# Q and K of an attention kernel as two fp32r parts on 32 rows, two heads in the two row halves of the array

## The edit

Q and K become two fp32r parts each, four products of 8 rows, 32 rows in all. Even heads stand on rows 0 to 34 of the array and odd heads on rows 64 to 98, in the maximum pass as in the score pass; the tiles hold two heads less side by side and fp32 in place of bf16. In the maximum pass the three rows of the maximum are zero. In the score pass the two masking matmuls of a pair come after both score matmuls. ScalarE makes the first part and VectorE the second; the third part, GpSimd's, is gone, and GpSimd fills the zero rows. The diff, cut to its core:

```diff
@@ -39,9 +39,12 @@
 CW = 512
 NC = T // CW
 TC = CW // P
-NPART = 3
+NPART = 2
 SK = NPART * NPART * DK
-SKM = SK + NPART
+MPART = 3
+SKM = SK + MPART
+RT = 64
+NU2 = P // RT
 VW = 2 * DK
 E = 8
...
@@ -154,9 +160,9 @@
             return ctx.enter_context(nc.semaphore(name))
 
 
-        qparts = nc.dram_tensor("qparts", [NC, NPART, DK, H, CW], BF16, kind="Internal").ap()
-        kparts = nc.dram_tensor("kparts", [NC, DK, NPART, H, CW], BF16, kind="Internal").ap()
-        mparts = nc.dram_tensor("mparts", [NC, NPART, H, CW], BF16, kind="Internal").ap()
+        qparts = nc.dram_tensor("qparts", [NC, NU2, NPART, DK, H // NU2, CW], F32, kind="Internal").ap()
+        kparts = nc.dram_tensor("kparts", [NC, NU2, DK, NPART, H // NU2, CW], F32, kind="Internal").ap()
+        mparts = nc.dram_tensor("mparts", [NC, MPART, H, CW], F32, kind="Internal").ap()
         attn_raw = nc.dram_tensor("attn_raw", [NG - 1, P, T], F32, kind="Internal").ap()
         recips = nc.dram_tensor("recips", [(NG - 1) * HG, T], F32, kind="Internal").ap()
         slot_x = nc.dram_tensor("slot_x", [MT * P, D], F32, kind="Internal").ap()
...
-        QA = sb("QA", [P, NC, HG, CW], BF16)
-        KA = sb("KA", [P, NC, HG, CW], BF16)
-        QB = sb("QB", [P, NC, HG, CW], BF16)
-        KB = sb("KB", [P, NC, HG, CW], BF16)
+        QA = sb("QA", [P, NC, HG // NU2, CW])
+        KA = sb("KA", [P, NC, HG // NU2, CW])
+        QB = sb("QB", [P, NC, HG // NU2, CW])
+        KB = sb("KB", [P, NC, HG // NU2, CW])
         VA = sb("VA", [P, NT, HG, VW])
...
         junk = sb("junk", [P, 3, CW], BF16)
 
-        QP = W2[:, :].bitcast(BF16)[:, 0:NC * NPART * CW].rearrange("p (c a n) -> p c a n", c=NC, a=NPART)
-        KP = probs[:, :, :, :].rearrange("p b h n -> p (b h n)").bitcast(BF16)[:, 0:NC * NPART * CW].rearrange(
-            "p (c a n) -> p c a n", c=NC, a=NPART)
+        QP = W2[:, :].rearrange("p (c a n) -> p c a n", c=NC, a=NPART)
+        KP = probs[:, :, :, :].rearrange("p b h n -> p (b h n)").rearrange("p (c a n) -> p c a n", c=NC, a=NPART)
         mpart = sb("mpart", [P, HG, NT, NC])
         mfull = sb("mfull", [P, NC, HG * TC])
         mrest = sb("mrest", [P, NC, HG * TC])
-        msplit = sb("msplit", [P, NC, NPART, HG * TC], BF16)
...
@@ -265,6 +269,13 @@
         def group(g):
             return bass.ds(g * HG, HG)
 
+        def pairs(g):
+            return bass.ds(g * (HG // NU2), HG // NU2)
+
+        def strip(h, rows):
+
+            return slice(RT * (h % NU2), RT * (h % NU2) + rows)
+
         block = ctx.enter_context(nc.Block())
 
 
...
@@ -272,24 +283,27 @@
         def _(sp):
             def load_k(dst, g, p, done):
 
-                sp.dma_start(dst[0:SK, p, :, :].rearrange("r h n -> r (h n)"),
-                             kparts[p, :, :, group(g), :].rearrange("k j h n -> (k j) (h n)").unsqueeze(0)
-                             .to_broadcast([NPART, NPART * DK, HG * CW])).then_inc(done, 16)
+                for u in range(NU2):
+                    src = kparts[p, u, :, :, pairs(g), :].rearrange("k a q n -> (k a) (q n)")
+                    sp.dma_start(dst[RT * u:RT * u + SK, p, :, :].rearrange("r q n -> r (q n)"),
+                                 src.unsqueeze(0).to_broadcast([NPART, NPART * DK, HG // NU2 * CW])).then_inc(done, 16)
 
             def load_q(dst, g, p, done):
 
-                sp.dma_start(dst[0:SK, p, :, :].rearrange("r h n -> r (h n)"),
-                             qparts[p, :, :, group(g), :].rearrange("i k h n -> (i k) (h n)").unsqueeze(1)
-                             .to_broadcast([NPART * DK, NPART, HG * CW])).then_inc(done, 16)
+                for u in range(NU2):
+                    src = qparts[p, u, :, :, pairs(g), :].rearrange("b k q n -> (b k) (q n)")
+                    sp.dma_start(dst[RT * u:RT * u + SK, p, :, :].rearrange("r q n -> r (q n)"),
+                                 src.unsqueeze(1).to_broadcast([NPART * DK, NPART, HG // NU2 * CW])).then_inc(done, 16)
 
             def load_m(g, p, done):
 
-                sp.dma_start(QA[SK:SKM, p, :, :].rearrange("a h n -> a (h n)"),
-                             mparts[p, :, group(g), :].rearrange("a h n -> a (h n)")).then_inc(done, 16)
+                for u in range(NU2):
+                    src = mparts[p, :, group(g), :].rearrange("a (q u) n -> a u q n", u=NU2)[:, u, :, :]
+                    sp.dma_start(QA[RT * u + SK:RT * u + SKM, p, :, :], src).then_inc(done, 16)
 
             def store_m(g, s):
                 sp.dma_start(mparts[s, :, group(g), :].rearrange("a h (i n) -> a (h i) n", n=P),
-                             mturn[:, s, :]).then_inc(m_out, 16)
+                             mturn[:, s % MTURNS, :]).then_inc(m_out, 16)
 
             def store_o(g, c):
                 sp.dma_start(attn_raw[bass.ds(g, 1), :, c * CW:(c + 1) * CW].rearrange("a p n -> (a p) n"),
...
@@ -309,14 +323,16 @@
 
             for k in range(NC + 1):
                 if k < NC:
-                    sp.wait_ge(p3_ok, 2 * k + 1)
-                    for j in range(NPART):
-                        sp.dma_start(kparts[k, :, j, :, :], KP[:, k, j, :]).then_inc(parts_out[k], 16)
-                    sp.wait_ge(p3_ok, 2 * k + 2)
-                    sp.dma_start(qparts[k].rearrange("i k h n -> (k h) i n"), QP[:, k, :, :]
-                                 ).then_inc(parts_out[k], 16)
+                    sp.wait_ge(r1_ok, 2 * k + 1)
+                    for u in range(NU2):
+                        for a in range(NPART):
+                            sp.dma_start(kparts[k, u, :, a, :, :], KP[u::NU2, k, a, :]).then_inc(parts_out[k], 16)
+                    sp.wait_ge(r1_ok, 2 * k + 2)
+                    for u in range(NU2):
+                        sp.dma_start(qparts[k, u].rearrange("b k h n -> (k h) b n"), QP[u::NU2, k, :, :]
+                                     ).then_inc(parts_out[k], 16)
                 if k:
-                    sp.wait_ge(parts_out[k - 1], 64)
+                    sp.wait_ge(parts_out[k - 1], PARTS_IN)
                     load_k(KB, 0, k - 1, kb_in[k - 1])
                     load_q(QB, 0, k - 1, qb_in[k - 1])
             for s in range(NC - 1):
...
-                             minus_one[:, :].unsqueeze(1).to_broadcast([NPART, NC * HG, CW])).then_inc(kone_in, 16)
+                for u in range(NU2):
+                    sp.dma_start(KA[RT * u + SK:RT * u + SKM, :, :, :].rearrange("a c h (i n) -> a (c h i) n", n=P),
+                                 minus_one[:, :].unsqueeze(1).to_broadcast([MPART, NC * HG // NU2 * TC, P])
+                                 ).then_inc(kone_in, 16)
                 for p in range(NC):
                     load_k(KA, 0, p, ka_in[p])
                     load_q(QA, 0, p, qa_in[p])
...
@@ -449,12 +467,10 @@
                 nc.gpsimd.tensor_tensor(rstd[:, TC * k:TC * k + TC], var_eps[:, TC * k:TC * k + TC],
                                         minus_half[:, 0:TC], ALU.pow).then_inc(rstd_ok, 1)
             route.pool_constants(pool)
-
-            for n in range(2 * NC):
-                dst = (KP, QP)[n % 2]
-                pool.wait_ge(p2_ok, n + 1)
-                nc.gpsimd.tensor_tensor(dst[:, n // 2, 2, :], rest[:, n % 2, :], dst[:, n // 2, 1, :],
-                                        ALU.subtract).then_inc(p3_ok, 1)
+            pool.wait_ge(route.cst, 3)
+            for a in (QB, KB):
+                for u in range(NU2):
+                    nc.gpsimd.memset(a[RT * u + SK:RT * u + SKM, :, :, :], 0.0).then_inc(b_set, 1)
 
             def place_v(g, p):
 
...
@@ -519,13 +535,11 @@
                 act.wait_ge(xt_ps, k + 1)
                 nc.scalar.activation(xnT[:, k * CW:(k + 1) * CW], psS[:, k, :], ACT.Copy).then_inc(xt_ok, 1)
 
-            def two_parts(n):
+            def high_part(n):
 
                 dst = (KP, QP)[n % 2]
                 act.wait_ge(qk_ps, n + 1)
-                nc.scalar.activation(dst[:, n // 2, 0, :], psM[:, n % 3, :], ACT.Copy).then_inc(p1_ok, 1)
-                act.wait_ge(r1_ok, n + 1)
-                nc.scalar.activation(dst[:, n // 2, 1, :], rest[:, n % 2, :], ACT.Copy).then_inc(p2_ok, 1)
+                nc.scalar.activation(dst[:, n // 2, 0, :].bitcast(F32R), psM[:, n % 3, :], ACT.Copy).then_inc(p1_ok, 1)
 
             def values_out(k):
                 act.wait_ge(v_ps, k + 1)
...
@@ -628,9 +642,7 @@
             for n in range(2 * NC):
                 dst = (KP, QP)[n % 2]
                 dve.wait_ge(p1_ok, n + 1)
-                if n >= 2:
-                    dve.wait_ge(p3_ok, n - 1)
-                nc.vector.tensor_tensor(rest[:, n % 2, :], psM[:, n % 3, :], dst[:, n // 2, 0, :],
+                nc.vector.tensor_tensor(dst[:, n // 2, 1, :].bitcast(F32R), psM[:, n % 3, :], dst[:, n // 2, 0, :],
                                         ALU.subtract).then_inc(r1_ok, 1)
 
                 if n == 3:
...
@@ -738,19 +750,21 @@
                 if it[0] == "turn":
                     s = it[2]
```

(82 more changed lines are left out.)

## The computation

```python
xn = _layernorm(x, axis=-1)
qkv = jnp.einsum('bsm,qhkm->qbhsk', xn, w_qkv)
scores = jnp.einsum('bhsk,bhtk->bhst', Q, K) / jnp.sqrt(d_k)      # d_k = 8, 2048 x 2048, causal
probs = jax.nn.softmax(jnp.where(causal, scores, -jnp.inf), axis=-1)
attn = jnp.einsum('bhst,bhtk->bhsk', probs, V)
s = jnp.einsum('bsd,md->bsm', attn_cat, w_o)
g = _silu(_L0_ffn_ref(xn, gate_w, w1, w2, w3))                    # top-2 of 8 experts, width 512
x = x + s * g
```

## Baseline

| | before |
|---|---|
| times of three runs, us | 701.59, 696.57, 699.73 (median 699.73) |
| span of the profiled execution, us | 694.0 |
| TensorE (PE) busy | 619.3 us, 89% of the span |
| weight loads (PEld), overlapping PE | 281.4 us, 41% |
| VectorE (DVE) busy | 484.6 us, 70% |
| ScalarE (ACT) busy | 366.5 us, 53% |
| GpSimd (POOL) busy | 140.8 us, 20% |
| mean granted TensorE clock | 0.898 |
| PE share of the chain that ended last | 75% |

### Its profile

One profiled execution on the slowest core, in us unless ns is written; L12 is line 12 of the kernel. 1 busy time (PEld: TensorE's weight loads), 2 busy tenths in 40 slices (PEclk: granted clock), 3 DMA queues, 4 the chain that ended last, 5 costly groups with the idle time before them and its releaser, 6 DMA issues.

```text
span 694.0 us, 13282 instructions
## 1 busy us (share of the span) xinstructions
PE 619.3 (89%) x3859; PEld 281.4 (41%) x3860; DVE 484.6 (70%) x1194; ACT 366.5 (53%) x505; POOL 140.8 (20%) x204
## 2 busy tenths in 40 slices
PE   4849969999996997899979999978999999999996
PEld 2612127888884332232323333223333324333343
DVE  7599955444442786479738888854888887885684
ACT  2500234555553565366636666653665666677673
POOL 5347792000000177100000000000000003430110
PEclk9855559999997899699969999996999999999898
DMA  7469501111113244111021111020111102202011
GB/s 224 155 214 293 168 26 48 48 46 49 46 43 99 87 120 116 33 34 54 19 71 52 65 55 56 31 59 31 57 60 55 62 25 74 64 1 54 1 32 30
DMA packets 41089, 49.61 MB, mean 71 GB/s; under 512 B 4587, under 2 KB 31355, under 8 KB 40835
## 3 DMA queue, kind: packets, MB, share of 16 engines
q1 hardware_dynamic: 32243, 38.05, 17.6%
q10 hardware_dynamic: 6736, 6.56, 3.1%
q0 software_dynamic: 2048, 4.20, 2.5%
HBM read 33.90 MB, written 14.84 MB: 70 GB/s over the span
## 4 chain that ended last, share of the span: by engine, by line
PE 75%; POOL 7%; issue 6%; DVE 6%; ACT 4%; DMA 2%; SPq 0%; DVEq 0%; ACTq 0%; POOLq 0%
PE psO L791 19%; PE psS L767 17%; PE psM L752 17%; PE psO L1212 5%; POOL slot_x L1028 4%; ACT probs L579 3%; PE psS L1174 3%; PE psS L1175 3%; PE psS L1176 3%; PE psS L772 2%; PE psM L1203 2%; POOL W L1092 2%; DVE junk L664 2%; DMA QA<-mparts 1%; PE psM L706 1%
## 5 line engine op out<-in xcount | busy, mean ns | idle before, releaser
L579 ACT ACTIVATE probs<-psS 128x1024 f32<-128x1024 f32 (+3 forms) x320 | 270.4, 895 | 180.4 <-PE psS L767 95.4
L661 DVE TENSOR_REDUCE mpart<-psM 128x1 f32<-128x512 f32 x384 | 242.3, 684 | 57.8 <-PE psM L752 57.6
L752 PE MATMUL psM<-KB,QB 72*128 72x512 bf16 (+3 forms) x640 | 219.8, 390 | 17.5 <-DVE mpart L664 8.3
L767 PE MATMUL psS<-QA,KA 75*128 75x512 bf16 (+3 forms) x640 | 181.5, 361 | 26.0 <-issue 14.1
L791 PE MATMUL psO<-probs,VA 128*16 128x512 f32 (+3 forms) x1280 | 147.1, 532 | 0.0
L752 PEld LDWEIGHTS psM<-KB,QB 72*128 72x128 bf16 x640 | 55.8, 100 | 197.1 <-DVE mpart L661 87.4
L664 DVE CUSTOM_DVE_ANT_0 junk<-psM,causal 128x128 bf16<-128x128 f32 (+3 forms) x256 | 114.6, 488 | 28.1 <-PE psM L752 26.0
L767 PEld LDWEIGHTS psS<-QA,KA 75*128 75x128 bf16 x640 | 61.0, 101 | 78.6 <-ACT probs L579 21.3
L1318 POOL DMA_INDIRECT W<-slot_y,rt_si x32 | 30.7, 958 | 139.4 <-DMA slot_y<-ff_y 129.9
L1236 DVE TENSOR_TENSOR probs<-probs,psS 128x512 f32<-128x512 f32 x39 | 26.8, 687 | 37.4 <-PE psS L1176 33.2
L772 PE MATMUL psS<-behind,identb 128*128 128x128 bf16 x256 | 51.6, 230 | 0.0
(11 more groups left out here) (165 smaller groups left out, 502.7 us busy)
## 6 DMA issues: line engine op xcount, KB each, us to landing
QB<-qparts SPq DMA_DIRECT2D x19, 288.0 KB
KB<-kparts SPq DMA_DIRECT2D x16, 288.0 KB
KA<-kparts SPq DMA_DIRECT2D x16, 288.0 KB
QA<-qparts SPq DMA_DIRECT2D x16, 288.0 KB
attn_raw<-xnT SPq DMA_DIRECT2D x12, 256.0 KB, 2.4
slot_x<-zeros SPq DMA_DIRECT2D x1, 2496.0 KB, 11.7
ff_xg<-slot_x SPq DMA_DIRECT2D x39, 64.0 KB, 1.8
slot_y<-ff_y SPq DMA_DIRECT2D x39, 64.0 KB, 1.5
```

Source lines behind the costliest of these rows:

```text
L579: nc.scalar.activation(probs[:, q % 2, 2 * p:2 * p + 2, 0:w], psS[:, 2 * p:2 * p + 2, 0:w], ACT.Exp, scale=SCALE).then_inc(s_exp, 1)
L661: nc.vector.tensor_reduce(out=mpart[:, h, i, c:c + 1], in_=psM[:, n % 3, :], axis=AX.X, op=ALU.max).then_inc(m_red, 1)
L752: nc.tensor.matmul(psM[:, n % 3, 0:w], QB[0:SK, i // TC, h, i % TC * P:(i % TC + 1) * P], KB[0:SK, c, h, 0:w], start=True, stop=True).then ...
L767: last = nc.tensor.matmul(psS[:, h, 0:w], KA[0:SKM, j // TC, h, j % TC * P:(j % TC + 1) * P], QA[0:SKM, c, h, first:CW], start=True, stop= ...
```

## Measured

New time over old: 1.2991, so slower.

The change made the kernel slower: 907.08 us in the median (903.88 to 908.83, four runs) against 700.0 us (696.57 to 701.59, four runs), a ratio of 1.2991 with a 95% interval of 1.2927 to 1.3056. The profiled execution's span grew from 694.0 to 904.5 us.

What follows compares the result with a forecast made beforehand. The prediction took TensorE to bound attention before and VectorE after; 39 us from three passes, 15 from the last pass and tail and 3 from the start summed to 57 us less, giving 643 us, eight times in ten 612 to 690.

Steps and rivals of the forecast that it cites:

- TensorE bounds the loop, with VectorE close behind: Attention loop before the change: TensorE busy 99.1 of 101 us in one pass, VectorE 84.0, so TensorE sets the time.
- A pair of heads in the two halves takes one matmul's time: Attention matmuls: two heads in the two row halves run together, a pair taking near 0.40 us instead of 0.60.
- TensorE then needs an estimated 65 to 80 us of each pass: Attention loop, each pass over four heads: TensorE's need falls to 65 to 80 us, from 99.1 busy of 101.
- the rival that was given: Attention pairs: halves don't overlap, 0.64 us against 0.60, 26 us more over 640 pairs, 725 us; slower by over 1%: 0.09.
- An fp32r matmul of 512 columns costs as much as a bf16 one: Attention matmuls: the type adds no time, judged from expert-stage neighbours that start 0.24 us apart and last 0.40 us.
- VectorE becomes the bound, and attention with its tail takes 54 us less (39 and 15): Attention: VectorE bounds at about 88 us a pass, saving 13 us in each of three; last pass and tail save 15.
- The start gains perhaps 3 us: Start of the kernel: one copy and one GpSimd subtraction fewer for each part, worth perhaps 3 us less.

## Review

### Why the prediction was wrong

**The main cause.** The change made the kernel slower because its matmuls work on 35 rows in place of 72 and 75, and with those the granted TensorE clock stayed at 0.50 of full speed through nearly all of attention. In the changed kernel it is 0.50 in a stretch in which TensorE is busy for 100.64 of 101 us; the kernel before has 0.97 between 356 and 457 us. With zero rows added up to 64, and nothing else that computes, the kernel took 757.28 us instead of 907.08 and the clock came back to 0.88. The kernel before, cut to 35 rows with its bf16, its copies and its order kept, took 1,031 us beside 697, with the clock at 0.50 in attention. Attention, from the first score matmul to the end, went from 471.7 to 668.5 us by the change, and back to 485.7 with 64 rows: 182.8 of the 196.8 us went with the filled rows and the clock that they brought back. In both kernels the clock falls while TensorE waits for copies at the start of attention (5.6 us before, 9.0 after the change); before, it was back some 12 us later, after the change it stayed down until the maximum pass was over, at about 840 us.

A TensorE that the records show as busy was not enough to lift the clock: it stood at 0.50 with TensorE busy for 100.64 of 101 us on 35 rows, and at 0.88 with 91.59 of 101 us on 64. What the records call busy, and what lifts the clock, are not the same here, and the rows of a matmul count.

**TensorE bounds the loop, with VectorE close behind.** Right for the kernel before: TensorE was busy for 99.1 of 101 us of attention. It is why a lower clock costs so much: TensorE's loss went straight into the time (219.1 us more of busy time, a span longer by 210.5), and VectorE's busy time in 101 us of attention fell from 84.0 to 56.7.

**A pair of heads in the two halves takes one matmul's time.** Right for the scores: at the half clock a pair takes 0.62 us, a single matmul 0.62, and with both heads in one half 1.05. Putting all heads in one half cost 150.8 us more at that clock.

**TensorE then needs an estimated 65 to 80 us of each pass.** This is the step that failed. It was worked out from durations at a clock of 0.97, and kept that clock for matmuls of half the rows. No term of the sum stood for the clock, and the rival that was given, halves that do not overlap, at 725 us, was the wrong one: they overlap, and the time was 907.

The clock is the larger part of this miss, not all of it. TensorE was busy for 435.7 us of attention before and 646.7 after the change; with the rows filled it was 447.5, and with bf16 besides 389.1. Even the last is only 11.6 us less than before for each of the four groups of heads, where the step wanted 19 to 34. Over the whole span of that kernel the score matmuls gained (134.2 us busy against 181.5 before); those of the maximum pass, which the step took to run in pairs as well, gained little (203.7 against 219.8). Their weight loads stood for 128.2 us between 320 and 640 us until VectorE had emptied a bank, which leaves few of them to run two at a time; this is read from the trace and not tested.

**An fp32r matmul of 512 columns costs as much as a bf16 one.** This failed too, by a smaller sum. The lines of the trace on which it rested are of the expert stage, where matmuls on all 128 rows follow each other without waits and the weight load is hidden: there the loads took 188 to 190 ns, and nothing was seen of them. In attention the maximum matmul waits for a free bank, and its load with it. With 64 rows the load took 194 ns in fp32r against 93 in bf16, and the matmul 504 ns against 396: the load is 101 ns longer, and the matmul 108. Going from fp32r to bf16 saved 78.3 us on 35 rows and 79.4 on 64. That these longer loads are all of it is not shown, since the bf16 kernels also move fewer bytes (37.57 MB against 48.89 on 35 rows, 38.04 against 49.84 on 64) and start attention earlier (by 12.6 and 27.8 us); within attention the difference is 51.6 us on 64 rows.

**VectorE becomes the bound, and attention with its tail takes 54 us less (39 and 15).** With the clock back and bf16 in the halves, attention took 434.1 us instead of 471.7, 37.6 us less, and the kernel 677.87 us in its one run against 697.35; it has two bf16 parts of Q and K where the kernel before has three. VectorE was then busy for 80.0 of 100 us and TensorE for 88.0, so neither alone bounds it. The direction was right under conditions that the change did not keep. In fp32r at 64 rows attention is 14.0 us longer than before, so with its type the change would have missed its gain with the clock up as well.

**The start gains perhaps 3 us.** The sign was wrong: the first score matmul came 13.7 us later. Of these, 10.2 us had gathered by the last expert matmul (it ended at 226.96 us in place of 216.75), and 3.4 are the longer wait for the copies. bf16 with the same halves and as many copies started at 223.4 us, 12.6 us earlier than fp32r, so the larger part goes with the type and its bytes; which copy or wait it is was not isolated.

What stays open: at how many rows the clock rises (35 did not do, 64 in each half did, 72 before did), and whether a matmul across all 128 rows would do better; neither was measured. What in the mix of matmuls decides, their rows alone or the share of those on 128 rows too, is open as well.

### What to carry to other kernels

Before packing small matmuls into parts of the array, cut the matmuls of the kernel at hand to the rows that the packing would leave them, and look at the granted clock: here that alone showed 0.50 and 1,031 us. Count a fall to half of the clock as a term of the sum: it was worth more than everything that the packing saved (182.8 us of attention went with the filled rows; the halves in bf16 with the clock up took 37.6 us off). If a packed matmul leaves rows of its half empty, fill them with zeros and look again (0.88 in place of 0.50 here), and count the copies of the zeros (a wait of 43.8 us in place of 9.0). And a type's price is to be read where its weight loads are exposed, as behind a wait for a bank (504 ns against 396 here), not from a stretch that hides them.

### What the runs showed of the hardware that was not expected

Rows that multiply by zero are enough to bring the clock back: the padding changed no result, and the clock between 457 and 558 us was 0.88 in place of 0.50.

The clock came back at the very end of the changed kernel as well, with 35 rows still in the score matmuls. Its windows there:

```profile
832.00:840.00 8.00, 8.00 (x36) 2.35 (x36) 2.90 (x9) 4.45 (x5) 0.83 (x4) 0.50 0.01 2
840.00:848.00 8.00, 8.00 (x51) 2.29 (x47) 5.71 (x5) 5.95 (x8) 0.00 (x0) 0.92 0.06 18
```

The last matmul of the maximum pass starts at 835.17 us. From then on TensorE has scores on 35 rows, and on 128 rows V's matmuls and a few smaller ones, and the clock rises. The kernel before, cut to 35 rows, whose heads do not overlap, stays at 0.50 for some 40 us past its last maximum matmul (942.62 us). It rises at about 984 us, when matmuls on 96 and 128 rows follow each other from 982.42 us on. That the larger part of 128-row matmuls in the mix lifts the clock fits both, but is an inference, not a test.

Filling rows with zeros by copies is dear in time. In the changed kernel TensorE waited 9.0 us for copies ahead of attention. With zeros for 29 rows of each half added, 512 bytes at a time, the wait was 55.5 us; with one wide copy for each half in their place it was still 43.8 us, and 21.6 in bf16. So the small pieces were the smaller part of it.
